# Two of three state additions and the outer tokens' small products moved to GpSimd

**Profiler page.** How to read it: one execution, slowest core, us unless ns; L and a number is a source line. 1 busy time by engine, 2 the same in 40 slices (tenths; PEclk the granted TensorE clock), 3 DMA queues, 4 the chain that set the end, 5 groups by cost and what they waited for, 6 DMA issues and landing times. The chain is left out here.

```text
span 9512.9 us, 79836 instructions
## 1 busy us (share of the span) xinstructions
PE 7699.4 (81%) x23600; PEld 4112.1 (43%) x23600; DVE 7065.1 (74%) x7230; ACT 3878.0 (41%) x4771; POOL 3852.1 (40%) x2054
## 2 busy tenths in 40 slices
PE   6777777799777777779977777777997777777899
PEld 3444444344344444434434444443443444444344
DVE  6888889742798888974278888897427988988741
ACT  4455444112544544411255454441124554554112
POOL 4655556000465555600046555560004655665000
PEclk7787787899778778789977877788997887887999
DMA  0000000000000000000000000000000000000000
GB/s 9 4 2 2 2 4 0 32 8 16 7 4 2 2 2 4 0 32 8 16 7 4 2 2 3 3 0 32 8 16 7 4 2 2 3 2 0 32 8 18
DMA packets 30923, 75.39 MB, mean 8 GB/s; under 512 B 3024, under 2 KB 20312, under 8 KB 28632
## 3 DMA queue, kind: packets, MB, share of 16 engines
q1 hardware_dynamic: 30680, 72.72, 2.1%
HBM read 55.94 MB, written 16.78 MB: 8 GB/s over the span
## 5 line engine op out<-in xcount | busy, mean ns | idle before, releaser
L395 POOL TENSOR_TENSOR arena<-arena 128x1024 f32<-128x1024 f32 x1024 | 1930.9, 1917 | 2754.5 <-DVE arena L1232 2754.5
L402 POOL TENSOR_TENSOR arena<-arena 128x1024 f32<-128x1024 f32 x1024 | 1923.2, 1909 | 2203.7 <-ACT arena L840 2203.7
L506 PE MATMUL p_y<-arena,ident 128*128 128x256 f32 x8192 | 2387.8, 438 | 59.5 <-POOL arena L395 59.5
L496 PE MATMUL p_dec<-amat,arena 32*128 32x512 f32 x4096 | 1499.9, 816 | 1129.0 <-ACT arena L861 1129.0
L506 PEld LDWEIGHTS p_y<-arena,ident 128*128 128x128 f32 x8192 | 1693.4, 219 | 1093.2 <-issue 793.7
L861 ACT ACTIVATE arena<-p_dec 128x1024 f32<-128x1024 f32 x1024 | 1046.5, 1022 | 819.4 <-PE p_dec L496 639.5
L496 PEld LDWEIGHTS p_dec<-amat,arena 32*128 32x128 f32 x4096 | 384.2, 229 | 1769.2 <-ACT arena L861 1469.5
L1404 DVE TENSOR_TENSOR arena<-arena,img 128x512 f32<-128x512 f32 x64 | 44.1, 692 | 735.8 <-ACT arena L1026 735.8
L877 ACT ACTIVATE arena<-p_du 128x1024 f32<-128x1024 f32 x256 | 262.2, 1024 | 781.1 <-DVE p_du L1200 781.1
L1218 DVE TENSOR_TENSOR arena<-arena,p_du 128x1024 f32<-128x1024 f32 x256 | 312.5, 1221 | 306.3 <-ACT arena L883 303.7
L697 PE MATMUL p_dec<-arena 128*128 (+1 forms) x1152 | 500.9, 592 | 3.4 <-ACT arena L1000 2.6
(11 more groups left out here) (165 smaller groups left out, 12393.0 us busy)
## 6 DMA issues: line engine op xcount, KB each, us to landing
xt<-in_x SPq DMA_DIRECT2D x64, 256.0 KB, 2.7
arena<-in_x SPq DMA_DIRECT2D x4, 4096.0 KB, 19.8
out<-arena SPq DMA_DIRECT2D x32, 512.0 KB, 2.8
arena<-in_block SPq DMA_DIRECT2D x4, 3280.0 KB, 10.5
arena<-in_block SPq DMA_DIRECT2D x4, 1920.0 KB, 7.5
c_off<-in_off SPq DMA_DIRECT2D x1, 288.0 KB
w_in_x<-in_W_in_x SPq DMA_DIRECT2D x1, 128.0 KB
w_in_z<-in_W_in_z SPq DMA_DIRECT2D x1, 128.0 KB
```

The source lines that it names most:

```text
L395: tt(part, part, c_rep, ALU.mult).then_inc(w_ready, 1)
L402: tt(pair(g[:, h, :, :], p).rearrange("p t (n d) -> p t n d", d=D), u_rep, b_rep, ALU.mult).then_inc(g_done, 1)
L496: i = mm(p_dec[:, n, :], delta[buf][ch, h, at:at + PX], amat[ch, h, :, :], start=True, stop=True)
L506: i = mm(yh, ident[:], hs[:, par, :, n * D:(n + 1) * D], start=n == 0, stop=n == N - 1)
```

**Starting point.**

- median of 3 runs: 9513.96 us
- the profiled execution's own time, and its span: 9514.73 us, 9512.9 us
- TensorE busy: 7699.4 us (81%)
- VectorE (DVE) busy: 7065.1 us (74%)
- ScalarE (ACT) busy: 3878.0 us (41%)
- GpSimd (POOL) busy: 3852.1 us (40%)
- mean granted TensorE clock: 0.844

**Task.**

```python
xz = xf @ W_in                          # xf: (pixels, 8 tokens, 32)
xp, z = xz[..., :DIN], xz[..., DIN:]    # DIN = 64
xs = concatenate([xp, xp[:, ::-1]])     # both ways over the tokens
dts, Bs, Cs = split(xs @ W_x)           # DSTATE = 16
delta = softplus(dts @ W_dt + b_dt + b_dt)
def step(hst, inp):                     # 8 tokens, one after the other
    d_t, u_t, B_t, C_t = inp
    dA = exp(d_t[:, :, None] * A)
    hst = dA * hst + (d_t * u_t)[:, :, None] * B_t[:, None, :]
    y_t = einsum('bdn,bn->bd', hst, C_t)
    return hst, y_t
ys = scan(step) + xs * Ds
y = (ys[:M] + ys[M:][:, ::-1]) * gelu(z)
```

**Modification.** Of the three additions that join both ways' states, those of plane pairs 3 and 2 go from VectorE to GpSimd (`add_late`); pair 1's stays on VectorE. As VectorE overwrites the PSUM buffers that the additions would read, ScalarE copies them first (`keep_late`) into decay planes that have been used up; the exponents that fill these planes again wait for the additions (`added`). The chain counts 14 operations in place of 16. The small products for the first two tokens (B times C, and the result times du) go from VectorE to GpSimd (`share`, `shares`) with one reduction left on VectorE, once a tile for both halves of the pixels in place of twice; TensorE adds their result once with an identity of twos, in place of twice with ones. ScalarE's and TensorE's slots are put in another order: the first two exponents come together, the copies and the tile's other work between the later ones, and the next slot's first inputs ahead of the softplus and the gates. Declarations are left out:

```diff
...
@@ -388,6 +393,9 @@
 
                 buf, s = (T.buf, (v - 1) // 2) if v else (1 - T.buf, 1)
                 par = (v + 1) % 2
+
+                pool.wait_ge(added, T.at(8, 2 * v + 2))
+                pool.wait_ge(chain, T.at(4 * OPS, OPS * v + OPS))
                 for r in range(4):
                     ns = slice(4 * r, 4 * r + 4)
                     part = hs[:, par, :, :].rearrange("p t (n d) -> p t n d", d=D)[:, :, ns, :]
@@ -402,25 +410,50 @@
                     tt(pair(g[:, h, :, :], p).rearrange("p t (n d) -> p t n d", d=D), u_rep, b_rep,
                        ALU.mult).then_inc(g_done, 1)
 
+            def add_late(T, v):
+
+                par = v % 2
+                for n, p in enumerate((3, 2)):
+                    pool.wait_ge(late, T.at(8, 2 * v + n + 1))
+                    to = pair(hs[:, par, :, :], p)
+                    tt(to, to, pair(dec[:, par, :, :], p), ALU.add).then_inc(added, 1)
+
+            def share(buf):
+
+                outer = bc_t[:, buf, :, 0:2, :]
+                tt(cb_mul[:], outer[:, :, :, 0:N], outer[:, :, :, N:2 * N], ALU.mult).then_inc(cb_mult, 1)
+
+            def shares(T):
+
+                pool.wait_ge(cb_sum, T.at(1, 1))
+                pool.wait_ge(y_done, T.at(4, 2))
+                for s in range(2):
+                    tt(cb_du[:, s, :, :, :], du_t[:, T.buf, s, :, 0:2, :],
+                       cb[:, s, :].unsqueeze(1).unsqueeze(3).to_broadcast([P, HALVES, 2, D]), ALU.mult).then_inc(cb_ok, 1)
+
             def slot(T, v):
-
-                pool.wait_ge(chain, T.at(4 * OPS, OPS * v + OPS))
-                if not (T.first and v == 0):
+                if T.first and v == 0:
+                    pool.wait_ge(chain, T.at(4 * OPS, OPS * v + OPS))
+                else:
                     times_c(T, v)
                 if not (T.last and v == 3):
                     if v == 3:
                         pool.wait_ge(misc_free, T.use("dut1") + 2)
+                        share(1 - T.buf)
                     inputs(*following(T, v))
+                if v == 0:
+                    shares(T)
+                add_late(T, v)
 
             def one_image(image):
                 T = lead_of(image)
                 pool.wait_ge(misc_free, T.use("dut1") + 2)
+                share(0)
                 inputs(0, 0, 0)
                 walk(pool, image, slot)
-                T = tail_of(image)
-                pool.wait_ge(chain, T.at(4 * OPS, OPS))
-                times_c(T, 0)
-
+                times_c(tail_of(image), 0)
+
+            pool.sem_inc(added, 2)
             pool.wait_ge(cleared, 2)
             with pool.Fori(0, IMAGES) as image:
                 one_image(image)
@@ -505,8 +538,7 @@
                 for n in range(4 * r, 4 * r + 4):
                     i = mm(yh, ident[:], hs[:, par, :, n * D:(n + 1) * D], start=n == 0, stop=n == N - 1)
                     if n == 0:
-                        for _ in range(2):
-                            mm(yh[:, 0:2 * D], ident[:], cb_du[:, s, h, :, :], start=False, stop=False)
+                        mm(yh[:, 0:2 * D], twice[:], cb_du[:, s, h, :, :], start=False, stop=False)
                         for c in range(CC):
                             at = c * TILE + s * PX
                             mm(order(yh.rearrange("p (t d) -> p t d", d=D), c), u[buf][:, h, at:at + PX], skip[:, h, :],
@@ -518,7 +550,7 @@
 
                 if v % 2:
                     pe.wait_ge(y_out, T.at(2, v // 2) + 1)
-                    pe.wait_ge(cb_ok, T.at(2, v // 2) + 1)
+                    pe.wait_ge(cb_ok, T.at(2, 2))
 
             def slot(T, v):
                 nb = 1 - T.buf
@@ -526,40 +558,48 @@
                 behind = not (T.first and v == 0)
                 if v == 3 and ahead:
                     pe.wait_ge(delta_ok, T.at(1, 2))
+                if ahead:
+                    exponents(T, v + 1, *following(T, v), 0)
+                    exponents(T, v + 1, *following(T, v), 1)
+                if v == 0 and not T.last:
+                    pe.wait_ge(x_in[nb], T.at(8, 16 if nb else 24))
+                    inner(T, nb, 0)
                 if behind:
                     before_sums(T, v)
-                for r in range(5):
-                    if ahead and r < 4:
-                        exponents(T, v + 1, *following(T, v), r)
-                    if behind and r > 0:
-                        sums(T, v, r - 1)
-                    if not T.last:
-                        if (v, r) == (0, 2):
-                            pe.wait_ge(x_in[nb], T.at(8, 16 if nb else 24))
-                            inner(T, nb, 0)
-                        if (v, r) == (0, 3):
-                            inner(T, nb, 1)
-                        if (v, r) == (0, 4):
-                            step_sizes(T, nb)
-                            step_sizes_out(T, 0)
-                    if (v, r) == (0, 4) and not T.first:
-                        turn_y(T, v, 1)
-                    if (v, r) == (1, 2) and not T.first:
-                        outputs(T)
-                    if not T.last:
-                        if (v, r) == (1, 3):
-                            step_sizes_out(T, 1)
-                        if (v, r) == (2, 2):
-                            b_and_c(T, nb)
-                        if (v, r) == (2, 4):
-                            pe.wait_ge(delta_ok, T.at(1, 2))
-                            turn_du(T, 0)
-                            turn_du(T, 1)
-                    if (v, r) == (2, 4):
-                        turn_y(T, v, 0)
-                    if (v, r) == (3, 4) and not T.last:
+                    sums(T, v, 0)
+                if v == 0 and not T.last:
+                    inner(T, nb, 1)
+                if v == 1 and not T.first:
+                    outputs(T)
+                if v == 2 and not T.last:
+                    b_and_c(T, nb)
+                if ahead:
+                    exponents(T, v + 1, *following(T, v), 2)
+                if behind:
+                    sums(T, v, 1)
+                if v == 0 and not T.last:
+                    step_sizes(T, nb)
+                if v == 1 and not T.last:
+                    step_sizes_out(T, 1)
+                if ahead:
+                    exponents(T, v + 1, *following(T, v), 3)
+                if behind:
+                    sums(T, v, 2)
+                    sums(T, v, 3)
+                if not T.last:
+                    if v == 0:
+                        step_sizes_out(T, 0)
+                    if v == 2:
+                        pe.wait_ge(delta_ok, T.at(1, 2))
+                        turn_du(T, 0)
+                        turn_du(T, 1)
+                    if v == 3:
                         gates(T, nb, 0)
                         gates(T, nb, 1)
+                if v == 0 and not T.first:
+                    turn_y(T, v, 1)
+                if v == 2:
+                    turn_y(T, v, 0)
 
             def begin(T, n):
 
@@ -858,13 +898,16 @@
                 if r == 0:
 
                     act.wait_ge(chain, T.at(4 * OPS, OPS * more))
+                if r == 1:
+
+                    act.wait_ge(added, T.at(8, 2 * more))
                 fn(pair(dec[:, more % 2, :, :], ROUNDS[r]), p_dec[:], ACT.Exp).then_inc(exp_done, 1)
 
             def first_inputs(T, more):
 
                 par = more % 2
                 act.wait_ge(g_done, T.at(16, 4 * more + 1))
-                act.wait_ge(chain, T.at(4 * OPS, OPS * more + 13))
+                act.wait_ge(late, T.at(8, 2 * more))
                 fn(p_du[:, 2 * par:2 * par + 2, :], pair(g[:, par, :, :], 0), ACT.Identity).then_inc(g_in, 1)
 
             def keep(T, v, p):
@@ -882,42 +925,63 @@
                     act.wait_ge(chain, T.at(4 * OPS, OPS * v + OPS + 7))
                     fn(pair(hs[:, par, :, :], 3), b[:, 1::-1, :], ACT.Identity).then_inc(kept, 1)
 
+            def keep_late(T, v, p):
+
+                par = v % 2
+                a, b = p_du[:, 2 * par:2 * par + 2, :], p_du[:, 2 - 2 * par:4 - 2 * par, :]
+                if p == 3:
+                    act.wait_ge(chain, T.at(4 * OPS, OPS * v + OPS + 9))
+                    fn(pair(dec[:, par, :, :], 3), a, ACT.Identity).then_inc(late, 1)
+                if p == 2:
+                    act.wait_ge(chain, T.at(4 * OPS, OPS * v + OPS + 11))
+                    fn(pair(dec[:, par, :, :], 2), b, ACT.Identity).then_inc(late, 1)
+
             def slot(T, v):
                 nb = 1 - T.buf
                 ahead = not (T.last and v == 3)
-                for r in range(3):
-                    if ahead:
-                        exponents(T, v + 1, r)
-                    keep(T, v, r + 1)
-                if not T.last:
-                    if v == 0:
-                        inner(T, nb, 0)
-                        inner(T, nb, 1)
-                    if v == 2:
-                        b_and_c(T, nb)
+                if ahead:
+                    exponents(T, v + 1, 0)
```

(88 more changed lines are left out.)

**After the run.** The edit cost 0.8% of the run time.

The changed kernel takes 9589.26 us (median of 4 runs, 9576.32 to 9604.72) against 9513.93 us: ratio 1.008, 95% interval 1.0063 to 1.0098. The profiled execution took 9595.04 us, with a span of 9593.2 us.

A forecast was written before the change was run, and what follows sets the result against it. VectorE, busy 624.76 of 700 us, was the bound; 15.2 us off each of 64 tiles, 973 us, would give 8540 us. With part of 330 us of copy waits back, it predicted 8480 us, 8 times in 10 within 8330 to 8700.

The forecast's parts named there:

- 88 us: Forecast length of a tile of four slots, down from 104 us: some 16 us saved, 1030 us in all.
- Both lie on VectorE's path: VectorE's moved additions (9.8 us a tile) and small products (5.4 us) were claimed to come off the time in full.
- 973 us forecast: 15.2 us a tile of VectorE's additions and small products, over 64 tiles; alone it would give 8540 us.
- their forecast 349: VectorE's two pairs of small products (1.00 and 1.73 us), 5.4 us a tile, 349 us in all.
- brings that copy earlier: ScalarE's new order brings the third copy earlier; VectorE's wait, 1.3 us a slot or 330 us, partly comes back.
- affordable at 351 of 700 us busy: ScalarE's two added copies of 1.02 us a slot were claimed to fit within its idle time.
- a few us a tile: ScalarE's softplus, now ahead of the next slot's first copy, was to hold the chain by this much.
- the 1.91 us of the sum: GpSimd's additions priced like its products; ten operations take 19.1 us a slot, close to the bound but not it.
- the way to a slower kernel: GpSimd's additions at 3.8 us plus the late copies' wait exceed 26 us a slot, near 9650 us; slower: 0.04.

The follow-up runs named there:

- three more mixtures of orders around it: Moved work in old order, with new order in each tile's last slot: 9284.93 us; plus later gate and earlier GpSimd additions: 9274.75; plus softplus taken apart: 9287.18.

**Why the prediction was wrong.**

The forecast was 8480 us, 1030 us faster, and the kernel became 75 us slower. A tile of four slots was to take 88 us; in the first image of the changed kernel it takes 105.8.

- **Main cause.** The VectorE time that the change took away came back as VectorE's waits, most of them for ScalarE. VectorE's busy time fell by 917.6 us (7065.1 to 6147.5), and its waits for ScalarE's copies of states, for the next slot's inputs and for TensorE's transposes grew by 1031.2 us (683.5 to 1714.7, of which 273.6 are the transposes). The largest is new: 797.0 us for the first of a slot's copies, which the recast order puts behind the second exponent, and so behind ScalarE's wait for TensorE's matmuls. Two parts can be told apart by runs: the moved work alone, in the old order, gained 252 us, and the new order cost 328 us on top of it.
- **The step that failed: "Both lie on VectorE's path".** The prediction took the time of the moved additions and small products off the kernel in full. Their size was right (973 us forecast, 917.6 found). But VectorE's 89% busy was read as the bound, while its chain waits for ScalarE's in-order queue at every second of its first nine operations, and ScalarE waits for TensorE. With half of TensorE's sums left out, the kernel before lost 147 us: VectorE was not alone on the path to begin with. The moved work in the old order brought 252 us of the 973, and the small products moved alone 185 of their forecast 349. Even these hold a saving of TensorE's that the prediction put at nothing: 512 matmuls fewer, 134.8 us busy in place of 243.1.
- **The second step: the new order "brings that copy earlier".** It shortened the wait for the slot's third copy from 303.7 to 161.2 us and the wait for the next inputs from 203.0 to 71.8, but at the price of the first copy and of the late ones. The order alone, in the kernel before, made it 392 us slower (9905.6 us); taken back with the work still moved, it gave 328 us (9261.6 us). That is the difference between a gain of 2.7% and a loss of 0.8%.
- **ScalarE's two added copies, "affordable at 351 of 700 us busy",** were judged by ScalarE's time and not by their places in its queue. The chain must wait for the first of them ahead of its operation 11, and the second can't start before that operation has ended. With the late copies cut to a thirty-second, 125 us came back.
- **The softplus, which was to hold the chain "a few us a tile",** fits in kind, but no run shows it alone: the third slot, which follows it, takes 31.5 us in place of 26.3 in the old order, where the softplus stands ahead of the third slot's inputs and the wait falls into the second slot. Two of its five steps cut short gave 99 us in the old order.
- **GpSimd's additions were priced too low, and it did not matter.** One took 2.36 us, between the 1.91 us of the sum and the 3.8 us of the way to a slower kernel that the prediction named. With the additions cut to 32 of 1024 columns the changed kernel took 9592 us, as with them whole, and in the old order 14 us less. The measured 9589 us lies near the 9650 us that this way named, but it did not come about by this way.
- **TensorE's clock was left out of the sum.** Of the changed kernel's 64 first slots 29 last about 30 us and 23 last 26 or 27 us, with the same instructions. In one of 30.30 us the mean granted clock was 0.83, in one of 26.20 us 0.96; the matmuls of one exponent took 2.08 us at 1.2 GHz and 1.13 us at 2.4 GHz, and ScalarE waited that much longer. At 26.2 us throughout, in place of the mean of 28.1, the kernel would be some 120 us faster (an estimate, 64 x 1.9 us, if no other slot gave it back). The clock may therefore hold a part of the 328 us that the order cost: from 100 to 800 us it was 0.79 in the changed kernel and 0.83 in the old order, and no run parts the two. It is not the whole, since the order alone cost the kernel before 392 us at 0.79 against 0.80.

What stays open is which loop sets each of the first three slots. It is none by itself: moving the first copy alone cut its wait from 797 to 293 us and made the kernel 74 us slower, as four other waits grew; bringing the inputs early in the old order made it 323 us slower (at a clock of 0.76 and 0.77 in place of 0.79 and 0.83); the old order and three more mixtures of orders around it took 9262 to 9287 us. Half of TensorE's sums are worth 216 us in the old order, at a clock that fell to 0.70. TensorE has one buffer for the exponents and one for the tile's products, so that it and ScalarE must take turns; a second buffer wasn't tried.

The best whole kernel of the study is the moved work in the old order, 9261.6 us: 2.7% faster than before and 3.4% faster than the change.

**What to carry to other kernels.**

A busy share near 90% says which engine has the least slack, not that its time falls straight through: before pricing work taken off it, count how many of its operations wait for a copy by another engine, and how much that engine has standing in its queue ahead of each copy. Move work and recast an order in two steps and time them apart; here one was worth 252 us and the other cost 328 us, and together they came to 0.8% slower. When a wait is taken away alone and its neighbours grow by as much, look at what feeds that queue before shuffling it further; here half of TensorE's sums were worth 216 to 297 us, more than any reordering of the old queue. And compare the granted clock of two orders before crediting a difference to the order.

**What the runs showed of the hardware.**

VectorE's operations on two operands in SBUF and GpSimd's hold each other up. In a kernel with the moved work and the softplus taken apart, VectorE's operations on the step sizes fell beside GpSimd's products that make the next inputs (timeline rows of VectorE and of GpSimd):

```profile
713.14 2.92 DVE L1363 SCALAR_TENSOR_TENSOR arena<-arena 128x1024 f32<-128x1024 f32 x1
715.99 2.93 DVE L1366 SCALAR_TENSOR_TENSOR arena<-arena 128x1024 f32<-128x1024 f32 x1
```

```profile
710.76 9.93 POOL L410 TENSOR_TENSOR arena<-arena 128x1024 f32<-128x1024 f32 x4
```

With the moved work in the old order, where GpSimd waits at this point, one such operation takes 1.22 us (group of the stretch from 100 to 1500 us):

```profile
L1203 DVE SCALAR_TENSOR_TENSOR arena<-arena 128x1024 f32<-128x1024 f32 x14 | 17.1, 1218 | 0.0
```

In the first of these kernels GpSimd's four products take 9.93 us. They take 7.5 us beside the chain's operations that have one operand in PSUM, and those keep their 1.23 us either way. The Trainium skill, "SBUF — State Buffer", section "Who interferes with whom", says that a VectorE instruction with two SBUF inputs contends with a GpSimd instruction that reads SBUF, and one with at most one such input, outside its two-port modes, does not; the trace agrees. In the changed kernel the wait for the late copy happens to keep the two apart: GpSimd stands idle for 11.1 us there.

The small products show the same thing. One of 128x128 cost VectorE 1.73 us before, more than the 1.22 us of an operation eight times its size, and GpSimd's products ran beside it. One of 128x32 took 0.19 us at 46.76 us, where GpSimd had stood idle, and 1.46 us at 410.80 beside GpSimd. So a good part of the 5.4 us a tile that the prediction priced as VectorE's work was probably this waiting; how much of the larger product's 1.73 us, no run shows, as GpSimd's products ran beside all 32 of the first image. GpSimd takes 0.40 us for a product of 128x128.

GpSimd's time differs between operations of the same size: 1.91 us for a product with an operand repeated along an axis, 2.36 us for an addition of two full planes. The operands seem to matter more than the arithmetic: a product of 64 columns with no repeated operand took 0.323 us. On the straight line through the additions (0.253 us for 32 columns, 2.361 for 1024) an estimate for 64 is 0.321, on that through the repeated products (0.402 for 128, 1.913 for 1024) 0.294. The Trainium skill, "GPSIMD Engine Reference", section 3.1, has 4497 ns for an addition of 2048 columns, which makes an estimate of 2.25 us for 1024: the additions agree within 5%, the products are faster.
